# Cross-attention with a gated output: the memory half of the gate computed by seven block products instead of eight

**Profile.** The page is one execution under the profiler, slowest core; times in us unless marked ns, Lnnn a source line. Parts: engine busy times, 40 slices in busy tenths (PEclk is TensorE's granted clock), DMA queues, the critical chain, the costliest instruction groups (busy, mean ns, idle before and its releaser), DMA issues.

```text
span 157.5 us, 1806 instructions; the slowest of 8 cores (154.3 to 157.5 us)
## 1 busy us (share of the span) xinstructions
PE 142.5 (90%) x744; PEld 121.7 (77%) x744; DVE 77.8 (49%) x98; ACT 57.2 (36%) x83; POOL 5.2 (3%) x19
## 2 busy tenths in 40 slices
PE   0499999699999999999999999999999999999920
PEld 0278888488998998888888888888898888888910
DVE  0193935898429744627298991110213521632850
ACT  3153744679138604115559800001111311322410
POOL 1000000000000000000000000000001011101020
PEclk9999999999999999999999999999999999999995
DMA  2999999999991000200003900000000030030303
GB/s 101 215 256 333 379 284 320 346 347 308 325 327 62 0 0 2 112 25 0 2 0 130 403 4 0 0 0 0 0 4 0 0 133 0 0 133 4 125 8 133
DMA packets 4616, 18.99 MB, mean 121 GB/s; under 512 B 512, under 2 KB 640, under 8 KB 3584
## 3 DMA queue, kind: packets, MB, share of 16 engines
q1 hardware_dynamic: 4320, 18.42, 35.0%
q10 hardware_dynamic: 288, 0.46, 0.8%
HBM read 16.78 MB, written 2.10 MB: 120 GB/s over the span
## 4 chain that ended last, share of the span: by engine, by line
PE 83%; DMA 4%; DVE 4%; issue 3%; ACT 2%; POOLq 0%; POOL 0%; SPq 0%; ACTq 0%
PE psum L502 79%; DMA wt_raw<-in_wt 4%; PE psum L565 3%; DVE g_l L325 3%; ACT g_h L212 1%; PE psum L595 1%; POOLq L37 0%; DVE memt_l L325 0%; ACT row L317 0%; ACT gate L307 0%; DVE wt_h L330 0%; DVE gate L442 0%; DVE row L449 0%; POOL stat L200 0%; ACT gate L302 0%
## 5 line engine op out<-in xcount | busy, mean ns | idle before, releaser
L502 PE MATMUL psum<-g_h,a_h 128*128 128x512 f32 (+1 forms) x72 | 26.7, 371 | 0.1
L502 PE MATMUL psum<-g_h,a_l 128*128 128x512 f32 (+1 forms) x72 | 26.4, 366 | 0.0
L502 PE MATMUL psum<-g_l,memt_h 128*128 128x512 f32 (+1 forms) x72 | 26.3, 366 | 0.0
L502 PE MATMUL psum<-g_h,memt_h 128*128 128x512 f32 (+1 forms) x72 | 26.3, 366 | 0.0
L502 PE MATMUL psum<-g_l,a_h 128*128 128x512 f32 (+1 forms) x72 | 26.3, 366 | 0.0
L502 PE MATMUL psum<-g_h,memt_l 128*128 128x512 f32 (+1 forms) x72 | 26.3, 365 | 0.0
L325 DVE TENSOR_TENSOR g_l<-g_raw,g_h 128x2048 fp32r<-128x2048 f32 x8 | 18.1, 2288 | 6.6 <-ACT g_h L212 6.6
L502 PE MATMUL psum<-wt_h,ct_h 128*128 128x512 f32 x32 | 13.2, 452 | 6.3 <-ACT ct_h L212 6.3
L302 ACT ACTIVATE gate<-psum 128x512 f32<-128x512 f32 (+1 forms) x9 | 5.0, 551 | 36.6 <-PE psum L502 36.5
L442 DVE TENSOR_TENSOR gate<-gate,mem 128x512 f32<-128x512 f32 (+1 forms) x9 | 5.7, 633 | 22.9 <-ACT gate L302 22.9
L212 ACT ACTIVATE g_h<-g_raw 128x2048 fp32r<-128x2048 f32 x8 | 15.2, 1923 | 5.0 <-DMA g_raw<-in_g 4.2
(11 more groups left out here) (66 smaller groups left out, 193.1 us busy)
## 6 DMA issues: line engine op xcount, KB each, us to landing
g_raw<-in_g SPq DMA_DIRECT2D x8, 1024.0 KB, 17.5
a_raw<-in_xt SPq DMA_DIRECT2D x4, 512.0 KB, 17.1
row<-in_x SPq DMA_DIRECT2D x4, 512.0 KB, 6.1
wt_raw<-in_wt SPq DMA_DIRECT2D x3, 512.0 KB, 11.2
out<-row SPq DMA_DIRECT2D x3, 512.0 KB, 2.6
ct_raw<-in_ct SPq DMA_DIRECT2D x4, 256.0 KB, 7.5
bias<-in_b_gate SPq DMA_DIRECT2D x1, 512.0 KB, 28.7
norm<-in_norm_w SPq DMA_DIRECT2D x1, 512.0 KB, 3.6
```

What stands on the lines that cost most here:

```text
L502: return nc.tensor.matmul(tile, a, m, start=start, stop=stop, skip_group_check=True)
```

**Starting point.**

| what | us |
|---|---|
| median of 3 runs (lowest, highest) | 158.90 (158.42, 158.94) |
| the profiled execution, its own time | 159.32 |
| its span on the slowest core (all cores: 154.3 to 157.5) | 157.5 |
| TensorE matmuls, busy | 142.5 (90%) |
| VectorE busy | 77.8 (49%) |
| ScalarE busy | 57.2 (36%) |
| DMA share of the span, main queue | 35.0% |

**Task.**

```python
memory_proj = einsum('bme,de->bmd', memory, W_mem)              # B=16, M=256, E=512, D=1024
scores = einsum('bnd,bmd->bnm', x, memory_proj) / sqrt(D)       # N=256
attn = softmax(scores, axis=-1)
memory_context = einsum('bnm,bmd->bnd', attn, memory_proj)
gate_input = concatenate([x, memory_context], axis=-1)
gate = sigmoid(einsum('bnf,df->bnd', gate_input, W_gate) + b_gate)
fused = x + gate * memory_context
out = fused * rsqrt(mean(fused ** 2, axis=-1) + 1e-6) * norm_w
```

**Patch.** The mem half is taken as a 2 x 2 grid of blocks: A11, A12, A21, A22 (rows of the first and the second sequence, first and second 512 of the sum) times B11, B12, B21, B22 (weights g2 by 512 of the sum and 512 output columns). It is computed in the Winograd form of Strassen's scheme, with seven block products instead of eight: sums S1 to S4 of A blocks and T1 to T4 of B blocks are formed by VectorE in float32 and cut into high and low parts, and the products M1 = A11 B11, M6 = S2 T2, M7 = S3 T3, M4 = A22 T4, M5 = S1 T1, M3 = S4 B22, M2 = A12 B21 are accumulated in banks that VectorE reads (`take`) and adds to (`put`) between them, as several outputs share a product. The transposed mem is copied by ScalarE as it is; the cuts come later. Both halves of mem are copied by ScalarE. The x half is evicted with the bias for three of the four output blocks. The order of the output units and the last operations follow the order of the products. Finally, ahead of the first transposes, the copies of mp now stand before the cut of the second g1 block on both engines.

```diff
+        X_BANK = [[4, 5, 6, 7], [1, 0, 2, 3]]
+        U_BANK, V_BANK, C11_BANK = [6, 7], [0, 1], [4, 5, 2]
+        QUARTER = [slice(0, 256), slice(256, BANK)]
+        PRODUCTS = ["M1", "M6", "M7", "M4", "M5", "M3", "M2"]
+        HIGHS = ["A11", "B11", "T2", "S2", "S3", "A22", "T3", "T4", "T1", "S1", "S4", "A12", "B22", "B21"]
+        LOWS = ["B11", "A11", "S2", "T2", "S3", "A22", "T3", "T4", "S1", "T1", "S4", "B22", "A12", "B21"]
+        SUMS = ["T1", "T2", "T4", "T3", "S1", "S2", "S4", "S3"]
...
+        UNITS = [(2, 0, 512, P21, 0), (3, 0, 512, P21, 1), (2, 512, 1024, P22, 0), (3, 512, 1024, P22, 1),
+                 (0, 512, 1024, P12, 0), (1, 512, 1024, P12, 1), (0, 0, 512, G11, 0), (1, 0, 256, G11, 1),
+                 (1, 256, 512, G11, 1)]
...
+                act.wait_ge(mem_mm, 4 * b + 2 * nb + 2)
+                copy(mem[:, NB * b + nb, HALF[1]], bank(MEM_BANK[b][2 * nb + 1])).then_inc(mem_copied, 1)
+            def memt_copy(b, j):
                 act.wait_ge(memt_mm, 4 * b + j + 1)
-                copy(memt_h[b][:, chunk(j), :], by_chunk(MEMT_BANK[b][j])).then_inc(memt_high, 1)
+                to = s_raw[(("A11", "A12"), ("S3", "A22"))[b][j // 2]]
+                copy(to[:, chunk(j % 2), :], by_chunk(MEMT_BANK[b][j])).then_inc(memt_copied, 1)
+            def high_b(name):
+                copy(b_h[name][:, :, :], b_raw[name][:, :, :]).then_inc(high, 1)
+            def high_a(name):
+                copy(s_h[name][:, :, :], s_raw[name][:, :, :]).then_inc(high, 1)
...
             a_cut(0)
             a_cut(1)
             g1_cut(0)
-            g1_cut(1)
             for n in range(NT):
                 act.wait_ge(mp_mm, 2 * n + 1)
                 copy(mp_raw[:, n, HALF[0]], bank(2 * n)).then_inc(mp_even_copied, 1)
+            g1_cut(1)
...
+                memt_copy(1, j)
+            act.wait_ge(x_mm, 4)
+            act.wait_ge(summed, sum_done("T2"))
+            high_b("T2")
+            act.wait_ge(summed, sum_done("S2"))
+            high_a("S2")
+            act.wait_ge(summed, sum_done("S3"))
+            high_a("S3")
+            high_a("A22")
+            act.wait_ge(x_mm, 6)
+            high_b("T3")
+            high_b("T4")
+            act.wait_ge(x_mm, 8)
+            high_b("T1")
+            high_a("S1")
+            act.wait_ge(product_mm, product_done("M1", 0))
+            copy(G11[:, 0, :], bank(U_BANK[0])).then_inc(m1_copied, 1)
+            high_a("S4")
+            high_a("A12")
+            act.wait_ge(product_mm, product_done("M1", 1))
+            copy(G11[:, 1, :], bank(U_BANK[1])).then_inc(m1_copied, 1)
+            act.wait_ge(g2_in[3], DMA)
+            high_b("B22")
+            act.wait_ge(product_mm, product_done("M6", 1))
+            act.wait_ge(g2_in[1], DMA)
+            high_b("B21")
...
+            for i in range(2):
+                act.wait_ge(product_mm, product_done("M4", i))
+                sigmoid(i, bank(V_BANK[i]))
+                square(i)
+            for i in range(2):
+                act.wait_ge(u4_added, i + 1)
+                sigmoid(2 + i, P22[:, i, :])
+                square(2 + i)
+            for i in range(2):
+                act.wait_ge(product_mm, product_done("M3", i))
+                sigmoid(4 + i, bank(U_BANK[i]))
+                square(4 + i)
...
+            def sum_of(name, out, left, right, op):
+                nc.vector.tensor_tensor(out[:, :, :], left[:, :, :], right[:, :, :], op).then_inc(summed, 1)
+                dve.wait_ge(summed, sum_done(name))
+            def low_b(name):
+                dve.wait_ge(high, high_done(name))
+                low(b_l[name][:, :, :], b_raw[name][:, :, :], b_h[name][:, :, :]).then_inc(low_of, 1)
+            def low_a(name):
+                dve.wait_ge(high, high_done(name))
+                low(s_l[name][:, :, :], s_raw[name][:, :, :], s_h[name][:, :, :]).then_inc(low_of, 1)
+            def evict(tile, i, bk, other):
+                nc.vector.tensor_tensor(tile[:, i, :], bank(bk), other, ALU.add).then_inc(evicted, 1)
...
+            sum_of("T1", b_raw["T1"], b_raw["T1"], b_raw["B11"], ALU.subtract)
             at_cut(1)
             g1_cut(3)
...
+            dve.wait_ge(mem_mm, 4)
+            dve.wait_ge(g2_in[3], DMA)
+            sum_of("T2", b_raw["T2"], b_raw["B22"], b_raw["T1"], ALU.subtract)
+            dve.wait_ge(g2_in[1], DMA)
+            sum_of("T4", b_raw["T4"], b_raw["B21"], b_raw["T2"], ALU.subtract)
+            dve.wait_ge(bias_in, DMA)
+            dve.wait_ge(x_mm, 2)
+            for i in range(2):
+                nc.vector.tensor_tensor(bank(X_BANK[0][i]), bank(X_BANK[0][i]), bias[:, HALF[0]], ALU.add
+                                        ).then_inc(bias_added, 1)
+            dve.wait_ge(mem_mm, 8)
+            sum_of("T3", b_raw["T3"], b_raw["T2"], b_raw["B11"], ALU.subtract)
+            low_b("B11")
+            dve.wait_ge(x_mm, 4)
+            for i in range(2):
+                evict(P21, i, X_BANK[0][2 + i], bias[:, HALF[0]])
+            dve.wait_ge(memt_copied, 8)
+            sum_of("S1", s_raw["S1"], s_raw["S3"], s_raw["A22"], ALU.add)
+            sum_of("S2", s_raw["S2"], s_raw["S1"], s_raw["A11"], ALU.subtract)
+            sum_of("S4", s_raw["S4"], s_raw["A12"], s_raw["S2"], ALU.subtract)
+            sum_of("S3", s_raw["S3"], s_raw["A11"], s_raw["S3"], ALU.subtract)
+            low_a("A11")
+            low_a("S2")
+            low_b("T2")
+            low_a("S3")
+            low_a("A22")
+            low_b("T3")
+            low_b("T4")
...
+            def take(tile, i, bk, done):
+                nc.vector.tensor_tensor(tile[:, i, :], bank(bk), tile[:, i, :], ALU.add).then_inc(done, 1)
+            def put(tile, i, bk, done):
+                nc.vector.tensor_tensor(bank(bk), bank(bk), tile[:, i, :], ALU.add).then_inc(done, 1)
+            dve.wait_ge(x_mm, 8)
+            for i in range(2):
+                evict(P22, i, X_BANK[1][2 + i], bias[:, HALF[1]])
+            for i in range(2):
+                evict(P12, i, X_BANK[1][i], bias[:, HALF[1]])
+            low_a("S1")
+            dve.wait_ge(bias_added, 2)
+            dve.wait_ge(m1_copied, 1)
+            put(G11, 0, C11_BANK[0], m1_added)
+            low_b("T1")
+            dve.wait_ge(evicted, evicted_done("X22", 1))
+            dve.wait_ge(m1_copied, 2)
+            for c in range(2):
+                nc.vector.tensor_tensor(psum[:, C11_BANK[1 + c], 0:256], psum[:, C11_BANK[1], QUARTER[c]],
+                                        G11[:, 1, QUARTER[c]], ALU.add).then_inc(m1_added, 1)
+            dve.wait_ge(product_mm, product_done("M6", 0))
+            take(P21, 0, U_BANK[0], u2_added)
+            low_a("S4")
+            dve.wait_ge(product_mm, product_done("M6", 1))
+            take(P21, 1, U_BANK[1], u2_added)
+            low_b("B22")
+            dve.wait_ge(product_mm, product_done("M7", 0))
+            take(P22, 0, V_BANK[0], m7_added)
+            dve.wait_ge(u2_added, 2)
+            put(P21, 0, V_BANK[0], p21_added)
+            low_a("A12")
+            dve.wait_ge(product_mm, product_done("M7", 1))
+            take(P22, 1, V_BANK[1], m7_added)
+            put(P21, 1, V_BANK[1], p21_added)
+            low_b("B21")
+            for i in range(2):
+                gate_mem(i)
+                add_x(i)
+            dve.wait_ge(m7_added, 2)
+            for i in range(2):
+                dve.wait_ge(product_mm, product_done("M5", i))
+                take(P22, i, U_BANK[i], u4_added)
+                put(P12, i, U_BANK[i], p12_added)
+                gate_mem(2 + i)
+                add_x(2 + i)
             dve.wait_ge(norm_in, DMA)
...
+            scale(2, 1, slice(0, D))
+            gate_mem(4)
+            add_x(4)
+            scale(3, 2, slice(0, D))
...
+            weigh(1, HALF[0])
             dve.wait_ge(weighted, 3)
             dve.wait_ge(rstd_done, NT)
-            nc.vector.tensor_scalar(row[:, n, SPLIT:], row[:, n, SPLIT:], rstd[:, n:n + 1], None, ALU.mult
+            nc.vector.tensor_scalar(row[:, 1, :SPLIT], row[:, 1, :SPLIT], rstd[:, 1:2], None, ALU.mult
                                     ).then_inc(scaled, 1)
+            scale(0, 3, HALF[0])
...
+            def over_x(h, n):
                 b = n // NB
                 pe.wait_ge(a_low, 2 * b + 2)
-                pe.wait_ge(g1_low, 2 * h + 2)
+                pe.wait_ge(g1_low, 2 * h + 1)
                 for k in range(KD):
+                    if k == 4:
+                        pe.wait_ge(g1_low, 2 * h + 2)
                     q, kk = 2 * b + k // 4, k % 4
...
+                    last = three(bank(X_BANK[h][n]), a_h[q][:, kk, tile_of(n % NB)],
+                                 a_l[q][:, kk, tile_of(n % NB)], g1_h[2 * h + k // 4][:, kk, :],
+                                 g1_l[2 * h + k // 4][:, kk, :], k == 0, k == KD - 1)
+                last.then_inc(x_mm, 1)
+            def product(a, b, i, tile, cols, start):
+                for kk in range(4):
```

(192 more changed lines are left out.)

120 lines of the change are left out of this document (38 added, 82 removed).

**Effect.** The kernel now needs 2.4% less time.

| | kernel before | changed kernel |
|---|---|---|
| median, us | 158.92 | 155.30 |
| lowest | 158.42 | 154.66 |
| ratio (95% interval) | | 0.9757 (0.9732 to 0.9782) |
| span of the profiled execution, us | 157.5 | 153.6 |

The change makes the kernel 3.6 us faster, where 6.8 us were forecast: 155.3 us against 152.1, and outside the range of 150.8 to 154.5. The first lines of the page after, and two windows of its slowest core (window, its length, busy us and instructions of PE, PEld, DVE, ACT and POOL, granted clock, DMA share, GB/s): from the first transpose to the last matmul, and the seven products alone.

The account below looks back on a forecast made before the run. TensorE was taken to bound the kernel by its number of matmuls, as long as operands are ready. 158.9 - 5.9 (matmuls) - 1.6 (gap) + 0.7 (tail) = 152.1 us, between 150.8 and 154.5.

Parts of the forecast that it names:

- the eighth block product: Products of the mem half: seven instead of eight, 5.4 us of the 5.9 us less on TensorE.
- TensorE alone bounds that stretch: From 32 us to the last matmul TensorE runs without a gap, so the number of matmuls sets the end.
- VectorE's added work: Eight sums, three more weight cuts and about ten bank passes: some 28 us on an engine half idle.
- the tightest hand-over: In the products, the sum put into M7's bank ahead of M4: about 1 us to spare.
- the removed matmuls: Behind 84.3 us, TensorE's matmuls take 59.6 us instead of 65.5: 5.9 us less.
- The gap ahead of the first transposes: TensorE's 1.60 us wait near the start should go with the mp copies ahead of a g cut: 1.6 us less.
- The tail: Behind the last product, a 512-column weigh and one more 0.75 us scale: 0.7 us more.
- The way to slower: VectorE's queue falls behind at four bank hand-overs; 12 us of TensorE waits make 164 us; slower given 0.04.

Follow-up runs that it names:

- the changed kernel again: The changed kernel, unaltered, run once more on another chip beside other variants: 153.20 us on pairs at full clock, against 157.07 for the kernel before.

**Why the prediction was right in its direction and wrong in its size.**

**The main cause of the gain is the eighth block product.** The changed kernel took 155.3 us against 158.9. On every core the time from the first transpose to the last matmul fell from 118.4 to 112.1 us, 6.4 us, at a granted clock of 1.00. With the 24 matmuls of one product issued twice it was 117.5 us, and the whole kernel took 160.7 us, 1.1 per cent slower than the kernel before: 5.4 us for one product, at 0.227 us a matmul, nothing absorbed. The rest is the smaller number of 256-column matmuls (24 instead of 96, at 0.12 us each where a full one takes 0.227: about 0.5 us) and 0.4 us ahead of the x block at 84.3 us. That last part was not in the prediction; 0.35 us of it is that the first matmul of this block is issued 0.03 us behind the last transpose of mem, and was 0.38 us behind it before.

**TensorE alone bounds that stretch: right.** The prediction had VectorE's added work, some 28 us, fit beside TensorE, with about 1 us to spare at the tightest hand-over and no stall above half a microsecond. VectorE's busy time rose by 27.9 us (77.8 to 105.7), and no two matmuls of the products start more than 0.24 us apart. The hand-over that was thought tightest, the sum put into the bank of the third product ahead of the fourth, ended at 121.39 us, and the matmul that needs it was issued at 122.53: 1.1 us to spare. The forecast of 5.9 us for the removed matmuls was 0.1 us off: from the start of the x block at 84.3 us to the last matmul it is 60.0 us, and was 66.0.

Two of the other terms failed, by 1.6 us each.

**The gap ahead of the first transposes: wrong.** The prediction took 1.6 us off for moving the copies of mp ahead of a weight cut, because the slowest core's trace shows a gap of that size. The gap does go, and nothing is gained. The measure here is the mean span of the later core of each neighbouring pair at full clock, as the starts vary. With that move alone the kernel before gained 0.03 us (157.04 against 157.07 us, with a standard error of 0.26 for the difference), and with it undone the changed kernel lost nothing (152.94 against 153.20). The time is that of the last of eight cores, and they start apart. The start of the chain on core 2 of the kernel before, the slowest one, then last mp matmul and first transpose of cores 1 and 2:

```profile
26.28 1.92 ACT L212 ACTIVATE g_h<-g_raw 128x2048 fp32r<-128x2048 f32 x1 [2.02 <-DMA g_raw<-in_g]
```

```profile
30.69 0.39 PE L502 MATMUL psum<-wt_h,ct_l 128*128 128x512 f32 x1
31.52 0.30 PE L565 MATMUL psum<-ident,mp_raw 128*128 128x128 f32 x1 [0.44 <-ACT mp_raw L212]
```

```profile
31.83 0.30 PE L565 MATMUL psum<-ident,mp_raw 128*128 128x128 f32 x1 [1.60 <-issue]
```

Core 2 is only 0.31 us behind core 1, which has little of the gap but ends its mp matmuls 0.85 us later (30.69 against 29.84). Even in that one execution the gap without its wait would give 0.7 us: the last core would then be core 5, 30.86 + 0.23 = 31.09 us.

That execution was also not the usual one. On seven of its eight cores the first transpose starts 5.57 us behind the landing of the second g1 block, the weights whose cut stood ahead of the copies (26.26 us on core 2), so there the old order did decide. But on the later core of each pair the block landed in that profile at 25.7 to 26.3 us, and in the other six profiles with pairs at full clock at 23.8 to 25.4 us; the last mp matmul of these cores was issued in that profile at 29.5 to 30.7 us, and in the others at 30.3 us or later. Worked out from these landings and the 5.57 us, an estimate, the old order would have held up one of those 16 later cores, by 0.3 us, and the other 15 not at all. A late block and early mp matmuls made the gap, and one profile was taken for the rule. In the profiled execution after, the first matmul of one core went only at 8.38 us, against 7.69 at the latest before, and its first transpose stands at 32.36. What makes a core's inputs late was not tried.

**The tail: mis-sized, with a wait left out.** 0.7 us more was forecast, for wider last operations; it is 2.35 us more (5.95 against 3.60), hence the other 1.6 us. The steps from the last matmul on, after against before: the last sigmoid starts 1.36 us behind it (0.31), the gate 0.65 behind that (0.42), the last sum of squares 1.13 behind the gate (0.92), the pow 1.14 with its hand-over (0.76), the last scalings 1.09 (0.61); the sum of squares itself is the same. The last three are the wider operations: 1.1 us where 0.7 was forecast, and 0.4 of it is GpSimd's pow, held up by a wider weighing on VectorE (1.05 us against 0.67). The first two, 1.3 us, are a backlog that the prediction put at nothing. ScalarE takes sigmoid and square of one unit before the sigmoid of the next, so that each sigmoid waits for VectorE to gate and add the unit before, and VectorE puts a scaling of 1.28 us and a weighing of 0.69 us ahead of that. With two squares moved behind the next sigmoid, the gate and sum of one unit moved ahead of that scaling and weighing, and TensorE untouched, the tail was 5.16 us and the later cores ended 0.96 us sooner (152.24 against 153.20 us, 0.79 of it in the tail). On cores with a granted clock of 0.82, where the products take longer, the backlog is not there: the last sigmoid starts 0.34 us behind the last matmul, and the tail is 4.71 us against 3.62 in the kernel before, 1.1 us for the wider operations alone. At full clock 0.5 us of the backlog was left by the reordering, and no run took that out.

**The sum, as measured:** 158.9 - 6.4 (matmuls and what stands between them) - 0 (gap) + 2.35 (tail) + 0.1 (last stores, mean of the cores) = 154.95 us, 0.35 us short of the 155.3 measured. The remainder is of the size of the later start of that profile's slowest core (0.43 us); whether the changed kernel starts some tenths of a microsecond later as a rule stays open.

**The way to slower:** it needed TensorE to wait 12 us at four hand-overs. It waited for none.

**What to carry to other kernels.**

Where one engine is busy without a gap, a trade of its work for more work on half-idle engines pays in full in that stretch, as long as their queues, walked in order, have each operand ready in time; here 5.4 us of TensorE for 28 us of VectorE and 16 of ScalarE. Ahead of taking a gap off, look at it on all cores and in more than one execution: a wait on the slowest core is worth at most its lead over the next one, and nothing where the input that makes it is rarely late on the core that ends last. And when the binding engine gets shorter, walk the queues of the others over the last ten microseconds: a fixed order such as sigmoid, square, sigmoid, square, harmless behind a slow producer (at a clock of 0.82 the reordering changed nothing), becomes the tail.

**What the runs showed of the hardware.**

GpSimd's pow of one column takes 0.55 us with VectorE idle. It takes the same beside a VectorE pass that has one of its two operands in a bank of psum, here for 0.47 us of the pow's 0.56 (the changed kernel again, core 0, clock 0.82):

```profile
151.84 0.69 DVE L587 TENSOR_TENSOR psum<-psum,P 128x512 f32<-128x512 f32 x1
...
152.06 0.56 POOL L252 TENSOR_TENSOR stat<-stat 128x1 f32<-128x1 f32 x1
```

Where it begins while VectorE multiplies two tensors from SBUF, it ends 0.41 us behind the end of that operation, on every core of every profile: 1.05 us beside a 512-column one that began 0.04 us before it, 0.79 beside a 256-column one that began 0.04 before it, and 0.67 in the kernel before, beside the same width begun 0.16 before it. An operation that VectorE begins later does not lengthen it (0.55 us, with a two-tensor product begun 0.21 us behind the pow). VectorE's own operations keep their 0.69 and 0.42 us. So a narrower or an earlier operation on VectorE gives the pow back its time, by the moment it ends. The Trainium skill, GPSIMD Engine Reference, section Specifications, says that GpSimd shares its SBUF interfaces with VectorE and that they contend where a VectorE instruction has two SBUF inputs; these rows agree, the one beside the psum operand too.
